# A graph network's last layer: edge products in two fp32r parts, 16-bit counts, and another split of the edge sum

**Profile.** The page is one execution under the profiler, slowest core; times in us unless marked ns, Lnnn a source line. Parts: engine busy times, 40 slices in busy tenths (PEclk is TensorE's granted clock), DMA queues, the critical chain, the costliest instruction groups (busy, mean ns, idle before and its releaser), DMA issues. The chain is left out here.

```text
span 3606.6 us, 59098 instructions
## 1 busy us (share of the span) xinstructions
PE 2867.7 (80%) x12870; PEld 2109.7 (58%) x12871; DVE 2393.1 (66%) x4961; ACT 1802.2 (50%) x5371; POOL 1545.8 (43%) x1910
## 2 busy tenths in 40 slices
PE   0495888888879789999678999999999934444799
PEld 0253444444445455555347999999999924444455
DVE  5233888988857688888575565555555479999212
ACT  0011788888822122222335665566665658888300
POOL 1574455555446444443114555444445444444000
PEclk6698999999989899999788999999999956666899
DMA  1334344444421455555228777777777545555200
GB/s 35 107 96 132 120 123 124 124 124 124 141 75 45 146 155 150 160 156 171 74 76 264 239 241 246 239 238 238 237 242 237 171 158 175 168 182 172 95 14 30
DMA packets 172177, 544.79 MB, mean 151 GB/s; under 512 B 53843, under 2 KB 54855, under 8 KB 171826
## 3 DMA queue, kind: packets, MB, share of 16 engines
q0 software_dynamic: 82000, 370.33, 32.7%
q1 hardware_dynamic: 69826, 127.73, 11.2%
q10 hardware_dynamic: 20304, 46.21, 4.2%
HBM read 460.66 MB, written 83.80 MB: 151 GB/s over the span
## 5 line engine op out<-in xcount | busy, mean ns | idle before, releaser
L2144 PE MATMUL pO<-wh,gT 128*128 128x384 f32 x3264 | 865.2, 339 | 16.4 <-ACT gT L2095 14.1
L759 POOL DMA_INDIRECT row<-fs_d,rec x400 | 437.8, 1095 | 551.7 <-PE pA L1279 212.5
L2144 PEld LDWEIGHTS pO<-wh,gT 128*128 128x128 f32 x3264 | 593.0, 188 | 25.3 <-ACT gT L2095 20.9
L2144 PE MATMUL pO<-wl,gT 128*128 128x384 f32 x1632 | 546.4, 335 | 0.0
L2158 DVE TENSOR_SCALAR cntge<-pT 128x768 int32<-128x768 int32 x137 | 131.2, 958 | 420.4 <-PE pT L482 215.2
L2270 PE MATMUL pC<-identb,own 128*128 128x128 bf16 x960 | 193.2, 305 | 235.8 <-ACT cntge L2251 120.9
L979 ACT ACTIVATE sj<-sj 128x96 f32<-128x96 f32 x1176 | 313.1, 268 | 90.9 <-DVE sj L1098 83.9
L759 POOL DMA_INDIRECT row<-y_d,rec x200 | 202.9, 1014 | 248.9 <-DVE acc L2343 198.9
L2095 ACT ACTIVATE gT<-cntge 128x256 fp32r<-128x256 f32 x822 | 294.7, 411 | 29.4 <-DVE cntge L2161 3.9
L2144 PEld LDWEIGHTS pO<-wl,gT 128*128 128x128 f32 x1632 | 307.5, 188 | 0.0
L1279 PE MATMUL pA<-row,share 128*128 128x384 f32 x768 | 265.6, 500 | 30.7 <-ACT share L1245 30.7
(11 more groups left out here) (367 smaller groups left out, 5948.7 us busy)
## 6 DMA issues: line engine op xcount, KB each, us to landing
fdt<-in_L_gnn_W_rel_dram SPq DMA_DIRECT2D x170, 384.0 KB
startrow<-seen_d ACTq DMA_DIRECT2D x141, 320.0 KB
raw<-in_L_gnn_W_rel_dram SPq DMA_DIRECT2D x34, 384.0 KB
row<-fs_d,rec POOLq DMA_INDIRECT x400
kept_d<-fdt SPq DMA_DIRECT2D x10, 384.0 KB
kept<-kept_d SPq DMA_DIRECT2D x1, 3840.0 KB
fs_d<-of SPq DMA_DIRECT2D x9, 388.0 KB
fd_d<-of SPq DMA_DIRECT2D x9, 388.0 KB, 2.5
```

The source lines that it names most:

```text
L759: pool.indirect_dma_start(b["row"][u][:, j, :].bitcast(words), None, table, bass.IndirectOffsetOnAxis(ap=b["rec"][u][:, 2 * j + field:2 * ...
L2144: last = pe.matmul(pO[:, q, 0:HALF], gT[:, c, half, :].bitcast(F32R), w[:, c, lo:up].bitcast(F32R), start=c == 0 and k == 0, stop=c == KC ...
```

**Old kernel.**

| what | value |
|---|---|
| median of 3 runs | 3604.05 us (3603.04 to 3604.49) |
| the profiled execution's own time | 3608.54 us |
| its span | 3606.6 us |
| memset of `counts`, the y-sum stage's first work on VectorE | 2894.20 us |
| first step of the y-sum loop | 2923.39 us |
| second step of that loop | 2932.57 us |
| a later pair of steps begins | 3094.74 and 3103.70 us |
| first and last matmul of `counts` by `acc` | 3468.6 and 3597.4 us |
| granted clock, 3380 to 3560 us | 1.00 |
| granted clock, 2940 to 2960 us (y-sum) | 0.67 |

**Computes.**

```python
# _graph_encoder, on h = relu(layernorm(x)); n = 1250, DIM = 768
seg = edge_type * n + dst
agg = segment_sum(x[src], seg);  cnt = segment_sum(ones, seg)
mean = agg.reshape(34, n, -1) / maximum(cnt, 1.0)
h1 = einsum('rni,rio->no', mean, W_rel) + x @ W_root + b_rgcn
xw = h1 @ W_gcn
dinv = rsqrt(segment_sum(ones, dst) + 1.0)
out = segment_sum(xw[src] * (dinv[src] * dinv[dst])[:, None], dst)
return out + xw * (dinv * dinv)[:, None] + b_gcn
```

**Patch.** In the y-sum stage the node numbers come by a broadcast load instead of ten small matmuls, and are kept in 16-bit floats; `counts` is in 16-bit integers, and ScalarE clears half of it. VectorE adds two of the four rows itself and compares two of the four slots; the other two rows are summed by TensorE with diagonal weights that ScalarE writes, and VectorE adds that sum to `acc`. The last stage becomes two blocks: the product with `W_gcn` and the product with `counts` each as three fp32r matmuls on high parts and rests that VectorE writes; the node's own term goes into the diagonal of `counts`.

```diff
-        counts = sb("counts", [P, NT, NT + 1, P], F32)
-        of_node = nrow
-        ACT_SLOTS = range(1, S)
+        counts = sb("counts", [P, NT, NT + 1, P], I16)
+            BY_DVE = 2
+            of_node = sb("of_node", [P, NP], F16, st)
...
+                    sp.dma_start(node_i, perm_d.partition_broadcast(P)).then_inc(nodes_in, 16)
...
+                    act.activation(rest, over(zero[:], 1, [P, (NT - LATER) * (NT + 1), P]), ACT.Copy).then_inc(cleared, 1)
...
+                            compare(i, u, 0)
+                            weight_ok.wait(act, i, u)
+                            summed.wait(act, i, u - 2)
+                            for k in range(S - BY_DVE):
+                                last = act.activation(share[u % 2][:, k, :], ident[:], ACT.Copy,
+                                                      scale=weight[u % 2][:, BY_DVE + k:BY_DVE + k + 1])
+                            last.then_inc(shared.sem, 1)
+                            compare(i, u, 1)
...
+                            for k in range(S - BY_DVE):
+                                for q, lo, up in HB:
+                                    last = pe.matmul(pR[:, q, 0:HALF], share[u % 2][:, k, :], b["row"][u][:, BY_DVE + k, lo:up],
+                                                     start=k == 0, stop=k == S - BY_DVE - 1)
...
-                    pre.mark(dve.memset(counts[:], 0.0))
-                    for t in range(NT):
-                        dve.tensor_scalar(diag[:, t, :], ident[:], permf[:, t:t + 1], None, ALU.mult).then_inc(diag_ok, 1)
-                    for t in range(NT):
-                        dve.wait_ge(evac_ok, t + 1)
-                        dve.tensor_copy(of_node[:, t * P:(t + 1) * P], pN[:, 0:P]).then_inc(node_ok, 1)
+                    dve.wait_ge(nodes_in, 16)
+                    dve.tensor_copy(of_node[:], node_i).then_inc(node_ok, 1)
+                    pre.mark(dve.memset(counts[:, 0:LATER], 0.0))
...
+                            for j in range(BY_DVE):
+                                dve.tensor_scalar(equal[u % 2][j], of_node[:], source[u % 2][:, j:j + 1], None, ALU.is_equal)\
+                                   .then_inc(equal_dve.sem, 1)
+                            add(i, u - 1, t[u])
...
-                            for j in range(S):
-                                used.wait(dve, i, u, j)
+                            for j in range(BY_DVE):
...
+            def parts(pe, dst, pairs):
+                for c, (rows_t, w) in enumerate(pairs):
+                    for k, (a, b) in enumerate(((0, 0), (0, 1), (1, 0))):
+                        last = pe.matmul(dst, rows_t[a].bitcast(F32R), w[b].bitcast(F32R),
+                                         start=c == 0 and k == 0, stop=c == len(pairs) - 1 and k == 2)
...
+                            if n == 0:
+                                pe.wait_ge(w_ok, KC)
+                            for q, lo, up in HB:
+                                last = parts(pe, pG[n % 2][:, q, 0:HALF],
+                                             [([x[:, c * P:(c + 1) * P] for x in hT[n % 2]], (wh[:, c, lo:up], wr[:, c, lo:up]))
+                                              for c in range(KC)])
+                            if n < NT - 2:
+                                turn(n + 2)
...
+                        for c in range(KC):
+                            dve.wait_ge(w_in[c // 2], 16)
+                            v.link(dve.tensor_copy(wh[:, c, :].bitcast(F32R), raw[:, c, :]))
+                            dve.tensor_tensor(wr[:, c, :].bitcast(F32R), raw[:, c, :], wh[:, c, :], ALU.subtract).then_inc(w_ok, 1)
...
+                            v.link(dve.tensor_copy(ch[t % 2][:].bitcast(F32R), counts[:, :, t, :]))
+                            dve.tensor_tensor(cr[t % 2][:].bitcast(F32R), counts[:, :, t, :], ch[t % 2][:], ALU.subtract)\
+                               .then_inc(ch_ok, 1)
...
+                        evacuate(dve, v, MOST, last_x[0][:], last_x[1][:], last_ok)
+                        cut_counts(0)
...
-                                last = pe.matmul(pG[t % 2][:, q, 0:HALF], counts[:, c, t, :], acc[:, c, lo:up],
-                                                 start=c == 0, stop=c == NT - 1)
-                        dve.tensor_tensor(split(done[t % 2][:]), halves(pG[t % 2]), split(acc[:, t, :]), ALU.add).then_inc(fin, 1)
```

More of the change, by code:

```diff
@@ L102, in gnn_kernel @@
         seen_d = dram("seen_d", (RELS, NP), F16)
+        perm_d = dram("perm_d", (NP,), I32)
         h0_d = dram("h0_d", (NP, D), F32)
@@ L111, in gnn_kernel @@
         C_TURNS, C_RANKS, C_PAIRS, C_MORE, C_REL = 0, 2, 3, 4, 8
-        tile_of_group = sb("tile_of_group", [1, TG], I32)
+        tile_of_group = sb("tile_of_group", [P, TG], I32)
         perm = sb("perm", [P, NT + 1], I32)
@@ L848, in load_records, with gather_rows @@
                 sp.sem_inc(b["sp_posted"], 1)
-        def gather_rows(pool, b, table, field, used, words=F32):
+        def gather_rows(pool, b, table, field, readers, words=F32):
             count_slots(pool, b)
@@ L860, in gather_rows @@
                     pool.wait_ge(b["rec_in"][w % U], i * 16 + 16 * (w // U + 1))
-                    used.wait(pool, i, w - U)
+                    for used in readers:
+                        used.wait(pool, i, w - U)
                     pool.sem_inc(b["posted"], 1)
@@ L1220, in _ @@
                     def _(pool):
-                        gather_rows(pool, b, fs_d[0:N], 0, summed)
+                        gather_rows(pool, b, fs_d[0:N], 0, (summed,))
                     @block.scalar
@@ L1928, in gnn_kernel @@
         F32R = mybir.dt.float32r
+        I16 = mybir.dt.int16
         with stage() as st:
@@ L1957, in gnn_kernel @@
             y_out = sems(st, "y_out0", "y_out1")
[L1958 removed]
+            rows_first, w_first, perm_out = sems(st, "rows_first", "w_first", "perm_out")
             t_ok = Signal(st, "t_ok", 1, 1)
@@ L1998, in _ @@
                             load(i, b)
+                    sp.dma_start(perm_d.rearrange("(t p) -> p t", p=P), perm[:, 0:NT], allow_slow_non_contiguous=True)\
+                      .then_inc(perm_out, 16)
                     for k in range(2):
                         sp.wait_ge(w_in[k], 16 * KC // 2 * RELS)
+                    sp.wait_ge(perm_out, 16)
                 @block.gpsimd
@@ L2206, in gnn_kernel @@
             of_rel = sb("of_rel", [P, S, RELS], F32, st)
-            weight = sb("weight", [P, S], F32, st)
+            weight = [sb(f"weight{k}", [P, S], F32, st) for k in range(2)]
+            share = [sb(f"share{k}", [P, S - BY_DVE, P], F32, st) for k in range(2)]
             source = [sb(f"source{k}", [P, S], F32, st) for k in range(2)]
-            permf = sb("permf", [P, NT], F32, st)
-            diag = sb("diag", [P, NT, P], F32, st)
+            node_i = nrow[:].bitcast(I32)
+            of_node = sb("of_node", [P, NP], F16, st)
+            zero = sb("zero", [P, P], F32, st)
             identb = sb("identb", [P, P], BF16, st)
@@ L2216, in gnn_kernel @@
             pC = [pb(f"pC{k}", [P, 3, 512], F32, st) for k in range(2)]
-            pN = pb("pN", [P, 512], F32, st)
-            dve_step, node_ok, diag_ok, evac_ok = sems(st, "dve_step", "node_ok", "diag_ok", "evac_ok")
-            used = Signal(st, "used", S, U, U)
+            pR = pb("pR", [P, 2, 512], F32, st)
+            dve_step, nodes_in, node_ok, zero_ok, cleared = sems(st, "dve_step", "nodes_in", "node_ok", "zero_ok", "cleared")
+            used = Signal(st, "used", BY_DVE, U, U)
+            summed = Signal(st, "summed", 1, U, U)
+            added = Signal(st, "added", 1, U, U)
             source_ok = Signal(st, "source_ok", 1, U, U)
-            far_ok = Signal(st, "far_ok", len(ACT_SLOTS), U, U)
-            equal_act = Signal(st, "equal_act", len(ACT_SLOTS), U, U)
-            equal_dve = Signal(st, "equal_dve", 1, U, U)
+            far_ok = Signal(st, "far_ok", S - BY_DVE, U, U)
+            equal_act = Signal(st, "equal_act", S - BY_DVE, U, U)
+            equal_dve = Signal(st, "equal_dve", BY_DVE, U, U)
             turned = Signal(st, "turned", 1, U, U)
@@ L2226, in gnn_kernel @@
             weight_ok = Signal(st, "weight_ok", 1, 0, U)
+            shared = Signal(st, "shared", 1, U, U)
+            LATER = NT // 2
             with nc.Block() as block:
@@ L2229, in _ @@
                 def _(sp):
+                    sp.dma_start(node_i, perm_d.partition_broadcast(P)).then_inc(nodes_in, 16)
                     load_records(sp, b)
+                    sp.wait_ge(nodes_in, 16)
                 @block.gpsimd
                 def _(pool):
-                    gather_rows(pool, b, y_d, 1, used, words=I32)
+                    pool.memset(zero[:], 0.0).then_inc(zero_ok, 1)
+                    gather_rows(pool, b, y_d, 1, (used, summed), words=I32)
                 @block.scalar
@@ L2239, in _, with compare @@
                     equal_act.open(act)
-                    act.wait_ge(node_ok, NT)
```

(229 more changed lines are left out.)

79 lines of the change are left out of this document (1 added, 78 removed).

**Estimate beforehand.** VectorE was taken to bound the y-sum and TensorE the last stage. 26 + 15 + 25 + 30 - 6 - 9 = 81 us less gave about 3523 us, range 3488 to 3560.

**After the run.** Faster: a run takes 2.8% less time than it did.

The changed kernel takes 3502.88 us (median of 4 runs, 3496.12 to 3506.09) against 3604.27 us of the kernel before measured beside it: ratio 0.9715, 95% interval 0.9699 to 0.9732, so 101 us less. Forecast were 81 us less. The profiled execution took 3503.37 us, its span 3501.7 us, 104.9 us under the span before.

The account below looks back on a forecast made before the run.

Parts of the forecast that it names:

- The saving of a y-sum step: Y-sum loop, VectorE bounding: 0.2 to 1.1 us saved a step, taken as 0.55, over 48 steps 26 us.
- the middle of the range taken for the comparisons: Y-sum step: second comparison adds at most 0.89 us, or nothing if 16-bit numbers halve both; 0.55 us step saving taken.
- Ahead of the loop: Before the y-sum loop: shorter memset and no chain of small matmuls and copies; loop begins about 15 us earlier.
- The memset: Ahead of the y-sum loop: the memset of 11.8 us becomes at most half as long.
- The edge sum: Last stage, TensorE bounding: three fp32r matmuls in 0.52 us against 0.646; from 129 to about 104 us, 25 less.
- 30 - 9 forecast: Last stage: first product's ten tiles from about 100 to 70 us, 30 less; about 9 us idle TensorE between blocks against.
- The way to the first product: Before the first product of the last stage: cutting `W_gcn` makes it about 6 us later.
- The way to the other side: Y-sum: TensorE at low clock stretches step to 10.5 us, 74 in all; last stage gains half: 3640 us; slower 0.04.
- a high clock in the y-sum: Y-sum: TensorE staying at the low clock held unlikely, as a busier TensorE got the full clock in the relation stage.

**Why the prediction was right in direction and place, and short in size.**

**The main cause.** Of the 101 us, 58 come from the new work split of the y-sum stage (the 48 steps that sum four gathered rows and count edges) and of what stands ahead of its loop: with that stage alone put back, and counts kept in 16 bits, the kernel took 3561.1 us. About 6 us are the shorter clearing of 16-bit counts by itself, and about 38 the last stage. In the y-sum, VectorE's own work sets the step, which fell from 9.02 to 8.11 us over 48 steps. In the last stage TensorE sets the time, and three fp32r matmuls take 0.52 us where an fp32 product took 0.646 us: with one fp32 matmul in place of the three the kernel took 3549.4 us, and a tile of the edge sum (the product with `counts`) 12.90 us instead of 10.33 us.

**The saving of a y-sum step was mis-sized.** The forecast bounded it between 0.2 and 1.1 us and took 0.55, 26 us in all; the loop gave 44.8 us. This is most of the 24 us by which the profile's saving of 104.9 us exceeds the forecast of 81. The terms: two weighted adds of 1.02 us go, the addition from PSUM is 0.94 us, and two comparisons take 50.3 / 48 = 1.05 us where one took 0.89. That is 2.04 - 0.94 - 0.16 = 0.94 us, against 0.91 us measured. What failed is the middle of the range taken for the comparisons: on 16-bit numbers one took 0.57 us and not 0.89. With 32-bit numbers put back the step grew by 0.65 us and the loop by 29.5 us; the kernel took 3538.1 us, 35 us more, and by its profile what exceeds the loop's part lies in stages ahead that are the same in both. The Trainium skill, "VectorE: DVE Perf Modes", section "The perf-mode tier table", puts an operation on one tensor and a scalar at 4x for bf16 and 2x for fp32, 693 ns against 1227 ns at 2048 elements. The trace agrees in kind, with fp16 in and bf16 out: a median of 546 ns against 879 ns at 1280 elements. Not foreseen was the end of the loop: from the last step's begin to the end of the last count it was 15.1 us and is 13.0 us. Of these 2.1 us, 1.0 is the last step's own shorter work; the rest lies behind it, where the last forty count matmuls took 2.75 us instead of 4.45, at a higher clock.

**Ahead of the loop, more than forecast.** 15 us were forecast, 19.7 measured. The memset was taken as at most half of 11.79 us and became 2.99 us, since VectorE clears half of an array of half the bytes. The Trainium skill, "VectorE: DVE Perf Modes", section "Zero memsets can be issued as uint32 (trn2)", has a zero memset of 16-bit data issued over half as many 4-byte elements; the trace shows it, as 7040 numbers stand there as 3520 uint32, and the 16-bit memset of the whole array took 5.92 us where the 32-bit one took 11.79 us. The chain of small matmuls and copies (13 us) gave way to a wait for one load: VectorE's copy of the node numbers ended at 2894.37 us, under 5 us into the stage.

**The last stage came close, in part by luck.** The edge sum lost 22.8 us (25 forecast). Three fp32r matmuls do follow each other in 0.52 us, 104 us for 200 groups of three, but it took 106.5 us. The difference is a cost that the forecast had no term for: ahead of the edge sum TensorE now stands idle for 5.2 us (1.1 us before), waiting for the last evacuation and the first cut of the counts, and then its first fifteen matmuls start 0.32 us apart instead of 0.17. The granted clock is there at the lower of its two levels (span; busy of PE, PEld, DVE, ACT, POOL; clock; DMA share; GB/s):

```profile
3387.00:3392.00 5.00, 4.82 (x15) 4.82 (x16) 2.35 (x3) 0.00 (x0) 0.00 (x0) 0.51 0.24 95
3392.00:3494.00 102.00, 101.63 (x587) 101.31 (x585) 35.97 (x35) 0.00 (x0) 11.40 (x9) 1.00 0.20 66
```

The product with `W_gcn`, with its waits and the idle time behind it, lost 21.5 us, close to the 30 - 9 forecast, but both terms were too large and cancel: the product alone went from 95.9 to 70.3 us, 25.6 less and not 30, as it had taken 96 us and not about 100; and the idle time behind it grew by 4.1 us and not 9. A tile of it takes 6.90 us instead of 9.56: 36 fp32r matmuls take 1.8 us less than 24 of fp32, and the wait for ScalarE's copy of the transposed tile, 0.9 us, is gone. The way to the first product, with the cut of `W_gcn` in it, grew by 5.7 us (6 forecast).

**The way to the other side did not come.** It was that TensorE would hold the low clock in the y-sum and set the pace. The granted clock there rose from 0.65 to 0.92, the window of the loop after (the same columns) reading

```profile
2910.00:3290.00 380.00, 267.19 (x2258) 189.49 (x2257) 337.28 (x705) 269.48 (x282) 187.07 (x188) 0.92 0.64 197
```

with TensorE busy 267 of 380 us, where before it was busy 195 of 417. TensorE's four added fp32 products a step stayed hidden behind VectorE, which is busy 337 of 380 us and waited for TensorE only after the last step (0.95 and 1.50 us). Nor did ScalarE's relief count: 60 us of extra work put on ScalarE left the step at 8.12 us.

**What to carry to other kernels.**

Where one engine works almost without pause, price each of its instructions in the form it will have after the change, data type included, before taking the middle of a range: a 16-bit input was worth 0.32 us on a comparison of 1280 elements, and about 30 us of this kernel's loop. Two fp32 operands cut in high part and rest, multiplied as three fp32r matmuls, pay where TensorE sets the time and another engine has room for the cutting: here 39 us at 320 products, against which stand about 10 us in which TensorE waited longer before its two products, and about 2 us at the lower clock behind the second wait. Moving two of four row sums from VectorE to TensorE, which idled, left VectorE the addition of the result, 0.94 us a step in place of 2.04; moving half a clear to ScalarE cost it nothing, as ScalarE was done before VectorE's other work ahead of the loop.

**What was not expected of the hardware.**

The forecast held a high clock in the y-sum likely, but had no term for what it gives. TensorE got eight more recorded matmuls a step there, and the forty count matmuls that were there already took 0.22 us each on average instead of 0.30, as the granted clock went from 0.65 to 0.92. With the old y-sum stage put back both were as before (0.65, 0.30 us); with the step stretched to 8.76 us by slower comparisons the clock was 0.87. As VectorE sets the pace, this shortened only the end of the loop, by about 1 us; no run here shows what it is worth where TensorE sets the pace. The other way round, 5.2 us of idle TensorE between the two products brought the lower clock for the first 5 us behind them, about 2 us of lost time on top of the gap.
